# Graph network kernel: GpSimd waits for a group's eight gathers to land before it issues the next group's

**Profile.** How to read it: one execution, slowest core, us unless ns; L and a number is a source line. 1 busy time by engine, 2 the same in 40 slices (tenths; PEclk the granted TensorE clock), 3 DMA queues, 4 the chain that set the end, 5 groups by cost and what they waited for, 6 DMA issues and landing times. The chain is left out here.

```text
span 16208.4 us, 329410 instructions
## 1 busy us (share of the span) xinstructions
PE 11029.6 (68%) x95350; PEld 9725.9 (60%) x95507; DVE 11355.8 (70%) x19693; ACT 5354.4 (33%) x10114; POOL 10106.7 (62%) x10482
## 2 busy tenths in 40 slices
PE   0166665666645587878677777777777777777586
PEld 0144443566534487878566766666666676666485
DVE  6777777544699723232488888888888888888724
ACT  0000000211144455555433333333333333333354
POOL 0177776777400275757377757767776777677474
PEclk9877777555555699999899989999999999999798
DMA  3122222222144565656434333333333333333364
GB/s 105 20 57 56 56 57 52 64 63 63 49 157 182 172 201 168 200 169 198 120 102 107 105 80 105 105 81 104 103 104 80 104 105 92 94 104 106 96 198 125
DMA packets 1284160, 1745.76 MB, mean 108 GB/s; under 512 B 576614, under 2 KB 828390, under 8 KB 1283174
## 3 DMA queue, kind: packets, MB, share of 16 engines
q1 hardware_dynamic: 960833, 1351.53, 26.0%
q0 software_dynamic: 317440, 348.12, 11.1%
q10 hardware_dynamic: 5040, 35.13, 0.5%
HBM read 1425.04 MB, written 308.76 MB: 107 GB/s over the span
## 5 line engine op out<-in xcount | busy, mean ns | idle before, releaser
L1133 POOL DMA_INDIRECT rows_buf<-feature_table,idx_buf x4960 | 5026.3, 1013 | 1695.1 <-issue 1489.0
L857 POOL DMA_INDIRECT rows_buf<-feature_parts,idx_buf x2176 | 2055.2, 944 | 958.2 <-issue 658.6
L869 ACT ACTIVATE sums_space<-banks 128x384 bf16<-128x384 f32 x3920 | 1658.5, 449 | 1270.8 <-PE banks L886 1248.5
L886 PE MATMUL banks<-table_parts,tmp 128*128 128x192 bf16 x13720 | 1783.0, 247 | 377.5 <-DMA tmp<-one_hots 377.2
L1150 ACT ACTIVATE sums_space<-onehot 128x448 bf16<-128x448 f32 (+1 forms) x1355 | 814.1, 601 | 3460.6 <-DVE onehot L1288 1445.2
L707 POOL DMA_INDIRECT rows_buf<-attention_table,idx_buf x1664 | 1571.3, 944 | 554.4 <-issue 554.4
L899 PE MATMUL banks<-sums_space,tmp 128*128 128x192 bf16 x13720 | 1779.0, 247 | 0.0
L1180 PE MATMUL banks<-attr_buf,params 128*128 128x256 f32 x5420 | 1488.8, 398 | 229.9 <-DMA attr_buf<-cell_attr 130.7
L1192 PEld LDWEIGHTS banks<-params,hidden 128*128 128x128 f32 x10840 | 1484.8, 199 | 50.5 <-issue 8.0
L1192 PE MATMUL banks<-params,hidden 128*128 128x128 f32 x10840 | 1494.0, 283 | 7.3 <-issue 7.3
L886 PEld LDWEIGHTS banks<-table_parts,tmp 128*128 128x128 fp8e4 x13720 | 1193.5, 98 | 407.5 <-issue 405.3
(11 more groups left out here) (380 smaller groups left out, 21913.8 us busy)
## 6 DMA issues: line engine op xcount, KB each, us to landing
tmp<-one_hots SPq DMA_DIRECT2D x1715, 448.0 KB
one_hots<-tmp SPq DMA_DIRECT2D x245, 448.0 KB
attr_buf<-attr SPq DMA_DIRECT2D x760, 128.0 KB, 2.2
attr_buf<-cell_attr SPq DMA_DIRECT2D x735, 128.0 KB
rows_buf<-feature_table,idx_buf POOLq DMA_INDIRECT x4960
gathered_rows<-rows_buf SPq DMA_DIRECT2D x208, 272.0 KB, 2.1
rows_buf<-gathered_rows SPq DMA_DIRECT2D x208, 272.0 KB
rows_buf<-feature_parts,idx_buf POOLq DMA_INDIRECT x2176
```

What stands on the lines that cost most here:

```text
L857: pool.indirect_dma_start(out=far_rows[:, u, t, :], out_offset=None, in_=table3, in_offset=bass.IndirectOffsetOnAxis(ap=idx_buf[:, u, t:t ...
L869: act.activation(cell_rows[:, q, 0:width], bank[q][:, 0:width], ACT.Copy).then_inc(s_cells_sb, 1)
L886: ins = pe.matmul(bank[q][:, j % 2 * 3 * D:(j % 2 + 1) * 3 * D], hot_buf[:, k, j, side * P:(side + 1) * P], table_parts[:, 2 * (k * CELLS ...
L1133: pool.indirect_dma_start(out=edge_rows[:, u, t, :], out_offset=None, in_=table, in_offset=bass.IndirectOffsetOnAxis(ap=idx_buf[:, u, t:t ...
```

**Old kernel.**

| | before |
|---|---|
| median of 3 runs | 16,215.58 us (16,213.43 to 16,216.27) |
| the profiled execution: time, span | 16,210.48 us, 16,208.4 us |
| TensorE matmul busy | 11,029.6 us (68%) |
| VectorE busy | 11,355.8 us (70%) |
| ScalarE busy | 5,354.4 us (33%) |
| GpSimd busy | 10,106.7 us (62%) |
| DMA, mean | 108 GB/s |
| mean granted TensorE clock | 0.835 of full speed |
| gathers of the maximum pass (L707) | 1,664, from 727.7 us to 2,804.9 us |
| gathers of the five hybrid passes (L1133) | 4,960, from 8,072.5 us to 15,182.6 us |

**Reference program.**

```python
# layer 0: attention; e is 4 heads per edge
e = leaky_relu(a_src[src] + a_dst[dst], 0.2)
m = segment_max(e, dst)                 # the maximum pass
...
# layer 2, five rounds: the hybrid edge passes
h = leaky(x @ W1[l] + b1[l]) @ W2[l] + b2[l]            # per node
e = leaky(edge_attr @ We1[l] + be1[l]) @ We2[l] + be2[l]  # per edge
msg = h[src] * e * dot_scale[l]
agg = segment_sum(msg, dst)
x = layernorm(x + agg * res_w[l]) * ln_g[l] + ln_b[l]
```

**Change tried.** After the eight gathers of a group GpSimd waits until the slot's semaphore has the value that the landing of all eight gives it, and then takes the next group. The added `sem_inc` is a marker between two waits that nothing waits for here. The same two lines go into `gather` (called by the maximum pass alone) and into GpSimd's loop of the hybrid pass. The strip passes' gathers (L857) are as before.

```diff
@@ gather()
                         pool.indirect_dma_start(
                             out=slot_rows(u, t), out_offset=None, in_=source,
                             in_offset=bass.IndirectOffsetOnAxis(ap=idx_buf[:, u, t:t + 1], axis=0),
                         ).then_inc(s_rows[u], 16)
+                    pool.wait_ge(s_rows[u], (i + 1) * (16 * G))
+                    pool.sem_inc(s_turn, 1)
```

**After the run.** The edit cost 11.7% of the run time.

| | before | after |
|---|---|---|
| median, 8 runs each | 16,214.5 us (16,210.29 to 16,224.1) | 18,102.88 us (18,096.6 to 18,110.65) |
| ratio, 95% interval | | 1.1165 (1.1153 to 1.1177) |
| profiled execution: time, span | 16,210.48 us, 16,208.4 us | 18,139.08 us, 18,137.4 us |
| GpSimd busy | 10,106.7 us | 9,996.1 us |
| VectorE busy | 11,355.8 us | 11,385.4 us |

A forecast was written before the change was run, and what follows sets the result against it. GpSimd, without slack, was taken to bound both loops: 620 x 3.1 = 1,922 us plus 208 x 2.9 = 603 us, together 2,525 us on top of 16,216 us, gave 18,740 us, range 18,250 to 19,250.

The forecast's parts named there:

- who sets the pace: Both changed loops: GpSimd paces them without slack, 10.51 us a hybrid group and 10.22 us a maximum-pass group; all added time counts.
- the landing: Per group, end of eighth gather to its landing: 3.1 us in hybrid passes, 2.9 us in maximum pass, together 2,525 us.
- a landing in the middle of a pass may be quicker: Both loops: an undisturbed mid-pass landing may beat the end-of-pass 3.3 and 3.5 us; 3.1 and 2.9 us taken.
- the end of a pass is an exception: Both loops: steady landings fit the 0.3 us gap, 3.3 us being exceptional; kernel stays at 16,216 us; within 0.2%, chance 0.02.
- The high side: Ways to a time above 18,740 us, from delayed landings or TensorE becoming the limit; range top 19,250, no separate chance.
- a lower granted clock of TensorE: TensorE, idle more, could be granted less than the first pass's 0.95 clock and become the limit; no size or chance given.
- landings delayed by loads of one-hot chunks: Bursts of one-hot loads could delay landings and lengthen the time; no size or chance given.

**Why the prediction was wrong in size and right in kind.**

**The main cause.** GpSimd issues the gathers of both loops back to back and sets the pace there. The change puts 828 waits behind the groups, and GpSimd stands still at each: the gap in front of a group grows from 0.3 us to 2.54 us in the maximum pass and 2.69 us in the hybrid passes, on average. In the maximum pass that is 1.6 us until the group's last gather has landed (its rows are there for the engine that waits) and 0.85 us, or 1.16 us in every fourth group, until GpSimd starts the next one, here called the restart. The stages' growth in the two traces, 493 us in the maximum pass and 1,421 us in the hybrid passes, is all but 15 us of the 1,929 us between the two profiled executions. With the same waits moved one gather later the kernel lost 758 us, two gathers later 63 us, and a whole group later nothing (ratio 1.0001, 0.9991 to 1.0011): the price is the part of landing and restart that GpSimd's next gathers no longer cover.

**Right: who sets the pace.** The prediction read from GpSimd's bare issue gaps, and from nothing but an index load at a pass's start ever holding it, that GpSimd has no slack in either stage. Had VectorE or TensorE set the pace, GpSimd would have waited for free slots before, and part of the new wait would have been hidden. Before, its gap was 0.305 us in front of every group, as inside the groups, so all of the new wait came on top. With the change in the maximum pass alone the kernel lost 489 us, 208 times 2.35 us.

**Wrong: the landing.** This is the step that failed. The prediction took 3.3 and 3.5 us from the end of the last gather of a stage to VectorE's start, and made 3.1 and 2.9 us per group of it, 2,525 us in all against 1,888 us measured. The gap grew by 2.39 us in the hybrid passes and 2.24 us in the maximum pass. The prediction had named the doubt that a landing in the middle of a pass may be quicker, and even the rival that the end of a pass is an exception. But it took off only 0.3 us more in the maximum pass, and in the hybrid passes nothing: 3.3 less the 0.3 that was there is 3.0, not 3.1. In the maximum pass before, the median over its 208 groups was 1.62 us, and the two last groups, 2.97 and 3.49 us, were the exception. The steady row was in the same trace: a gather that ended at 2,506.22 us with VectorE at work on its rows at 2,507.84. In the hybrid passes before, the landing itself, by its semaphore, took 1.6 us in the median and 1.9 us on average. Which gather was the eighth of its group had to be counted back over the stage; the end of the stage needed no counting, and there the landing was twice as long. Why the last landings are late is open; it was not tried.

**Left out: the restart.** The prediction put nothing for the time between the landing and GpSimd's next gather. With a landing of 1.62 us alone its sum would have been 828 x (1.62 - 0.31) = 1,085 us, 17,300 us in all, further off on the other side. GpSimd does not start when the semaphore comes, as VectorE does within about 0.1 us; its next gather starts 0.85 us later, and 1.16 us where the loop branches back. Before, this was hidden, because GpSimd's queue passed the waits of a group 15.2 us before the group's first gather started (median of the maximum pass; for one group 2,501.4 us against 2,516.51). A wait for GpSimd's own last work takes that lead away each time. What the 0.85 us consist of is open. The landing priced too high and the restart left out had opposite signs, so the total was less wrong than either term; that was luck.

**Left out: a stop in every twelfth group.** After the change the second gather of every twelfth group starts 1.4 to 1.9 us after the end of the first instead of 0.3 us. That is 26 us in the maximum pass and 76 us in the hybrid passes, about a twentieth of the slowdown, and neither landing nor restart explains it. Its cause is open.

**Given back: some disturbance.** The hybrid passes' gathers took 4,899.2 us of GpSimd's time instead of 5,026.3, 127 us less, or 0.2 us a group. This is why these passes lost only 2.29 us a group: the gap in front grew by 2.39 us and the stop in every twelfth group makes 0.12 us of each. The prediction had no term for it.

**The high side.** The prediction named two ways to a longer time: a lower granted clock of TensorE, and landings delayed by loads of one-hot chunks. TensorE's granted clock did fall in the first hybrid pass, from 0.95 to 0.87 of 2.4 GHz, but its matmuls were busy for 1,158 of 1,643 us, and GpSimd's own time accounts for the growth. Late landings exist (in the first hybrid pass after the change the gap's nine-in-ten value is 3.3 us, its median 2.5), and they are in the 2.29 us. They go with the one-hot loads: in the hybrid passes before, 114 of 117 landings took over 2.0 us where SyncE had issued such a load in the 2 us ahead of the eighth gather's end, and 30 of 359 where the last one was over 4 us back. The kernel was not run without these loads.

The Trainium skill, "DMA: Bandwidth & Descriptors", section "Anatomy of one DMA — SWDGE (gpsimd) path", gives about 2.0 us of fixed cost for one such transfer, most of it the receipt of the last write. This case's trace agrees in order of size: 1.6 us from the end of GpSimd's 0.94 us of work to the consumer's start.

**What to carry to other kernels.**

When an engine that issues transfers back to back is made to wait for its own last transfer, price the wait as landing plus restart (here 1.6 and 0.85 us) less the gap that is there, per wait, and take the landing from the middle of the stage and from many groups, not from its last transfer. A wait that is moved behind one or two more issues costs a part or nothing: here 11.65% became 4.64%, 0.36% and nothing for one, two and eight gathers of distance. A queue that runs ahead of its engine hides what its waits and branches cost; whatever stops the queue at the engine's own last result brings that cost out.

**What the runs showed of the hardware that was not expected.**

GpSimd needs 0.85 us from a landing that other engines see at once to the start of its next gather (1.16 us with the loop's branch), though its queue passes the last of the waits in front of that gather within 0.1 us: after the change, VectorE starts on the rows at 2,005.53 us, GpSimd's queue is past the waits at 2,005.6 and the gather starts at 2,006.38.

Without waits for its own gathers GpSimd's queue ran 15.2 us, twelve gathers, ahead of its work in the maximum pass (median of 208 groups).

In every twelfth group, 96 gathers apart, GpSimd needs longer where a wait has just held it. In the maximum pass with the change the second gather starts 1.86 us after the end of the first (0.30 us in the other groups); with the wait one gather later, the gather behind it starts 3.1 us after the landing (0.8 us in the other groups). In the kernel before, and with the wait two gathers or a whole group later, no such stop is seen.

A gather of 128 rows takes 0.94 us on GpSimd, or up to 1.65 us in the hybrid passes before. In the first of them 145 of 992 gathers took over 1.02 us, and all of them lay in part beside one instruction of VectorE, L1260, which reads two operands from SBUF. Two other instructions, L1313 and L1318, read two operands from SBUF as well, and none of the 290 gathers that lay beside one of these, but not beside L1260, took over 1.02 us. One of the long gathers in the timeline of before:

```profile
9206.87 1.64 POOL L1133 DMA_INDIRECT rows_buf<-feature_table,idx_buf  x1 [0.30 <-issue]
...
9207.00 0.68 DVE L1260 SCALAR_TENSOR_TENSOR hidden<-hidden 128x512 f32<-128x512 f32 x1
9207.73 0.62 DVE L1318 TENSOR_TENSOR sums_space<-onehot,sums_space 128x448 bf16<-128x448 f32 x1
```

The gather is 0.7 us longer than most. The Trainium skill, "GPSIMD Engine Reference", section "Specifications", says that GpSimd shares its SBUF interfaces with VectorE and contends with instructions of two SBUF inputs. The trace agrees for L1260, with up to 0.7 us for one gather, and not for L1313 and L1318. With the wait for the landing, 97 of 992 gathers of the first pass were that long instead of 145, which fits the 127 us that came back; that this is the reason was not tested by itself.
